# Soft mixture of a four-layer kernel: slot maxima spread once a batch and added by VectorE, four of the next batch's maxima moved behind the logits

### Which function is being tuned?

```python
xn = rms_norm(x, gamma_x)
se = rms_norm(slot_embeds, gamma_slot)            # 8 experts x 64 slots = 512 slots
logits = jnp.einsum('bsd,etd->bset', xn, se)
dispatch = jax.nn.softmax(logits, axis=1)         # over the 512 tokens, for each slot
slots = jnp.einsum('bsd,bset->betd', xn, dispatch)
h = jax.nn.gelu(slots @ w1, approximate=False)
processed = h @ w2
combine = jax.nn.softmax(logits.reshape(b, s, e * t), axis=-1)   # over the 512 slots, for each token
out = jnp.einsum('bnd,bsn->bsd', processed.reshape(b, e * t, d), combine)
```

### What does the change do?

The slot maxima of a batch are spread once over all partitions by one matmul (`spread_slot_top`), in the second logits bank, and ScalarE copies them to SBUF (`slot_top`). VectorE adds them to the logits of each tile (`below_slot_top`) instead of the four two-row matmuls; ScalarE takes the dispatch weights from that tile. In tiles 2 and 3 the slot part goes ahead of the token part. The slot maxima 2 and 3 of the next batch go behind the slot matmuls, and the split and the transposes of the maxima behind them.

```diff
 # VectorE
+        def below_token_top(s, u, i):
+            if i == 0:
+                dve.wait_ge(top_ok, 8 * s + 8)
+            upto(dve, turned_mm, 4 * s + i - 1)
+            nc.vector.tensor_scalar(shifted[:, i % 2, :], ps[:, BK_LOGIT + i % 2, :], top[:, u, T + i:T + i + 1],
+                                    None, ALU.subtract).then_inc(shifted_ok, 1)
+        def below_slot_top(s, i):
+            if i == 0:
+                dve.wait_ge(slot_top_ok, s + 1)
+            upto(dve, weight_ok, 4 * s + i - 1)
+            nc.vector.tensor_tensor(below_top[:, i % 2, :], ps[:, BK_LOGIT + i % 2, :], slot_top[:, :],
+                                    ALU.add).then_inc(below_ok, 1)
             for i in range(T):
                 if live(s):
                     dve.wait_ge(logit_mm, 4 * s + i + 1)
-                    (shift by the token's maximum)
+                    if i < 2:
+                        below_token_top(s, u, i)
+                        below_slot_top(s, i)
+                    else:
+                        below_slot_top(s, i)
+                        below_token_top(s, u, i)
...
                 if live(f) and i == 1:
                     top_unit(f, fu, 0)
-                if live(f) and i == 2:
-                    top_unit(f, fu, 1)
-                    top_unit(f, fu, 2)
-            if live(f):
-                top_unit(f, fu, 3)
-                (split of the slot maxima)
+            if live(f):
+                top_unit(f, fu, 1)
             if live(p):
                 dve.wait_ge(y_ok, 2 * p + 2)
                 take_moments(core, dve, ln_y, lambda t: y[:, t, :], p)
...
                         nc.vector.tensor_scalar(slot_in[:, t, :], wide(t)[:, 0:D], slot_rsum[:, t:t + 1], None,
                                                 ALU.mult).then_inc(slot_ok, 1)
-            if live(f):
+                    if live(f):
+                        top_unit(f, fu, 2 + j)
...
+            if live(f):
+                split_top(f, fu)
                 top_unit(f, fu, 4)
                 top_unit(f, fu, 5)
 # ScalarE
         def dispatch_weights(s, i):
-            act.wait_ge(rank_mm, 4 * s + i + 1)
+            act.wait_ge(below_ok, 4 * s + i + 1)
...
-            nc.scalar.activation(weight[:, i, :], ps[:, BK_LOGIT + i % 2, :], ACT.Exp).then_inc(weight_ok, 1)
+            nc.scalar.activation(weight[:, i, :], below_top[:, i % 2, :], ACT.Exp).then_inc(weight_ok, 1)
+        def keep_slot_top(f):
+            act.wait_ge(slot_top_mm, f + 1)
+            upto(act, below_ok, 4 * f)
+            nc.scalar.copy(slot_top[:, :], ps[:, BK_LOGIT + 1, :]).then_inc(slot_top_ok, 1)
...
                 nc.scalar.copy(top_row[...]).then_inc(row_ok, 1)
             if live(s):
                 load_table(ACT.Gelu, 2 * s + 1)
                 ... (two copies of the transposed slots)
+            if live(f):
+                keep_slot_top(f)
 # TensorE
         def logits(s, u, i):
             if i >= 2:
-                pe.wait_ge(weight_ok, 4 * s + i - 1)
+                pe.wait_ge(below_ok, 4 * s + i - 1)
-        def subtract_top(s, u, i):
-            (four a batch: ones x top_row, 2 rows, into the logits bank)
+        def spread_slot_top(f, fu):
+            pe.wait_ge(row_ok, f + 1)
+            nc.tensor.matmul(ps[:, BK_LOGIT + 1, :], ones[:, :], top_row[:, fu, :, :], start=True,
+                             stop=True).then_inc(slot_top_mm, 1)
                 for i in range(1, T):
                     logits(s, u, i)
-                    subtract_top(s, u, i - 1)
                     turn(s, i - 1)
...
-                    for k in ((0, 1), (2,), (3,))[i - 1] if live(f) else ():
-                        top_unit(f, k)
-                subtract_top(s, u, 3)
+                    if i == 1 and live(f):
+                        top_unit(f, 0)
+                        top_unit(f, 1)
                 for j in range(2):
                     if j == 1:
-                        if live(f):
-                            top_rows(f)
                         turn(s, 3)
                     ... (slot matmuls of half j)
                     last.then_inc(slot_mm, 1)
+                    if live(f):
+                        top_unit(f, 2 + j)
             if live(s):
                 for e in range(T):
                     if e == 2 and live(f):
-                        top_unit(f, 5)
+                        top_rows(f)
+                        top_unit(f, 4)
                     ... (transpose of slot tile e)
-            elif live(f):
+            if live(f):
                 top_unit(f, 5)
-            if live(f):
+                spread_slot_top(f, 1 - u)
                 top_unit(f, 6)
             if live(s):
                 pe.wait_ge(slotT_ok, 2 * s + 2)
                 for j in range(FF // P):
+                    if j == 1 and live(f):
+                        pe.wait_ge(slot_top_ok, f + 1)
```

More of the change, by code:

```diff
@@ L807, in causal_attention @@
         v_mm, v_ok = L.sem("v_mm"), L.sem("v_ok")
-        top_mm, top_ok, hi_ok, parts_ok = L.sem("top_mm"), L.sem("top_ok"), L.sem("hi_ok"), L.sem("parts_ok")
+        top_mm, top_ok, parts_ok = L.sem("top_mm"), L.sem("top_ok"), L.sem("parts_ok")
         row_mm, row_ok, row_in = L.sem("row_mm"), L.sem("row_ok"), L.sem("row_in")
@@ L959, in split_top @@
                     src = top[:, :, half * HH:half * HH + HH]
-                    nc.vector.tensor_scalar(top_parts[:, half, :, 0, :], src, -1.0, None, ALU.mult).then_inc(hi_ok, 1)
-                    dve.wait_ge(hi_ok, k + 1)
+                    nc.vector.tensor_scalar(top_parts[:, half, :, 0, :], src, -1.0, None, ALU.mult).then_inc(parts_ok, 1)
+                    dve.wait_ge(parts_ok, 2 * k + 1)
                     nc.vector.scalar_tensor_tensor(top_parts[:, half, :, 1, :], src, -1.0,
@@ L1307, in top_rows @@
                 def top_rows(b, half):
-                    pe.wait_ge(parts_ok, 2 * b + half + 1)
+                    pe.wait_ge(parts_ok, 2 * (2 * b + half + 1))
                     for t in range(T):
@@ L1414, in soft_mixture @@
     top_row = early.take([2, T, P], BF16, rows=2)
-    shifted = late.take([2, E_T])
+    shifted, below_top = late.take([2, E_T]), late.take([2, E_T])
+    slot_top = late.take([E_T])
     weight = late.take([2 * T, N])
@@ L1427, in soft_mixture @@
                                                     L.sem("tokenT_bf_ok"))
-    top_mm, top_ok, hi_ok, parts_ok = L.sem("top_mm"), L.sem("top_ok"), L.sem("hi_ok"), L.sem("parts_ok")
+    top_mm, top_ok, parts_ok = L.sem("top_mm"), L.sem("top_ok"), L.sem("parts_ok")
     row_mm, row_ok = L.sem("row_mm"), L.sem("row_ok")
-    logit_mm, shifted_ok, rank_mm, weight_ok = (L.sem("logit_mm"), L.sem("shifted_ok"), L.sem("rank_mm"),
-                                                L.sem("weight_ok"))
+    logit_mm, shifted_ok, below_ok, weight_ok = (L.sem("logit_mm"), L.sem("shifted_ok"), L.sem("below_ok"),
+                                                 L.sem("weight_ok"))
+    slot_top_mm, slot_top_ok = L.sem("slot_top_mm"), L.sem("slot_top_ok")
     turned_mm, combine_ok = L.sem("turned_mm"), L.sem("combine_ok")
@@ L1475, in top_unit, with split_top @@
             nc.vector.reduce_max(top[:, fu, i:i + 1], ps[:, BK_TOP + i % 2, :], AXX).then_inc(top_ok, 1)
+        def below_token_top(s, u, i):
[10 more added lines that the diff above has]
+                                    ALU.add).then_inc(below_ok, 1)
+        def split_top(f, fu):
+            dve.wait_ge(top_ok, 8 * f + 4)
+            upto(dve, row_mm, f)
+            nc.vector.tensor_scalar(top_parts[:, :, 0], top[:, fu, 0:T], -1.0, None,
+                                    ALU.mult).then_inc(parts_ok, 1)
+            dve.wait_ge(parts_ok, 2 * f + 1)
+            nc.vector.scalar_tensor_tensor(top_parts[:, :, 1], top[:, fu, 0:T], -1.0, top_parts[:, :, 0],
+                                           ALU.mult, ALU.subtract).then_inc(parts_ok, 1)
         def step(s, u):
@@ L1526, in step @@
                                                 ALU.mult).then_inc(slot_ok, 1)
+                    if live(f):
+                        top_unit(f, fu, 2 + j)
+            elif live(f):
+                top_unit(f, fu, 2)
+                top_unit(f, fu, 3)
             if live(f):
+                split_top(f, fu)
                 top_unit(f, fu, 4)
@@ L1658, in step @@
                 act.wait_ge(row_mm, f + 1)
-                upto(act, rank_mm, 4 * (f - 1))
+                upto(act, slot_top_mm, f - 1)
                 nc.scalar.copy(top_row[:, 1 - u, :, :], row_ps[0:2, 0:E_T].rearrange(
@@ L1668, in step @@
                                    ps[:, BK_T + j, 0:2 * P]).then_inc(slotT_ok, 1)
+            if live(f):
+                keep_slot_top(f)
+            if live(s):
                 upto(act, slot_out_mm, 2 * s)
@@ L1699, in logits, with turn @@
             if i >= 2:
-                pe.wait_ge(weight_ok, 4 * s + i - 1)
+                pe.wait_ge(below_ok, 4 * s + i - 1)
```

(19 more changed lines are left out.)

### What does the profiler show before the change?

How to read it: one execution, slowest core, us unless ns; L and a number is a source line. 1 busy time by engine, 2 the same in 40 slices (tenths; PEclk the granted TensorE clock), 3 DMA queues, 4 the chain that set the end, 5 groups by cost and what they waited for, 6 DMA issues and landing times.

```text
span 1395.5 us, 30107 instructions
## 1 busy us (share of the span) xinstructions
PE 1282.3 (92%) x10596; PEld 780.6 (56%) x10596; DVE 1115.4 (80%) x3149; ACT 832.8 (60%) x1540; POOL 642.7 (46%) x954
## 2 busy tenths in 40 slices
PE   4989899887879999999999999986999999999997
PEld 2656666665545454444555454433567667666674
DVE  5899998767788999999999998864677777777763
ACT  3444445555358888888888888764444444453543
POOL 3444544566545666666666666452222223222211
PEclk9999999999889999999999999997999999999999
DMA  6000000003223333333333333200000000000000
GB/s 192 27 1 1 1 1 1 3 8 107 79 65 102 108 109 108 110 107 108 109 112 110 112 110 103 64 3 1 1 8 16 9 8 16 9 8 16 9 16 16
DMA packets 61303, 73.03 MB, mean 52 GB/s; under 512 B 5540, under 2 KB 50020, under 8 KB 61156
## 3 DMA queue, kind: packets, MB, share of 16 engines
q1 hardware_dynamic: 61156, 71.13, 17.4%
HBM read 32.77 MB, written 29.36 MB: 45 GB/s over the span
## 4 chain that ended last, share of the span: by engine, by line
PE 72%; DVE 12%; issue 5%; DMA 4%; ACT 4%; POOL 3%; SPq 1%; POOLq 0%; DVEq 0%; ACTq 0%
PE ps L1273 9%; PE ps L1219 6%; PE ps L526 5%; PE ps L1765 4%; PE ps L1813 4%; PE ps L1803 4%; PE ps L1701 4%; PE ps L1791 4%; PE ps L1233 3%; DVE att_stacks L266 3%; PE ps L1714 3%; DMA att_prep<-att_prep 3%; PE ps L503 2%; PE ps L1346 2%; PE ps L513 2%
## 5 line engine op out<-in xcount | busy, mean ns | idle before, releaser
L1133 ACT ACTIVATE att_e<-ps 128x512 f32<-128x512 f32 x640 | 349.1, 602 | 63.5 <-PE ps L1219 58.9
L1085 POOL TENSOR_SCALAR_AFFINE_SELECT att_e<-att_e 128x512 f32<-128x512 f32 (+1 forms) x320 | 174.7, 547 | 205.7 <-ACT att_e L1133 194.7
L1219 PE MATMUL ps<-att_stacks 50*128 50x384 bf16 (+3 forms) x1024 | 215.3, 305 | 13.9 <-ACT att_e L1133 9.3
L1233 PE MATMUL ps<-att_stacks 48*128 48x384 bf16 (+3 forms) x1024 | 209.2, 305 | 8.1 <-DVE att_top L948 3.9
L1273 PE MATMUL ps<-att_e,att_v 128*32 128x256 f32 (+2 forms) x2560 | 207.6, 397 | 7.4 <-POOL att_e L1085 5.8
L945 DVE TENSOR_REDUCE att_top<-ps 128x2 f32<-128x1024 f32 x128 | 155.1, 1215 | 24.5 <-PE ps L1253 22.8
L1219 PEld LDWEIGHTS ps<-att_stacks 50*128 50x128 bf16 x1024 | 70.1, 95 | 164.2 <-issue 72.4
L947 DVE TENSOR_REDUCE att_top<-ps 128x2 f32<-128x768 f32 x128 | 121.6, 950 | 12.6 <-PE ps L1253 11.0
L1475 DVE TENSOR_REDUCE moe_top<-ps 128x1 f32<-128x512 f32 x128 | 84.4, 681 | 13.0 <-PE ps L1694 12.9
L1253 PEld LDWEIGHTS ps<-att_future_bf 64*128 64x128 bf16 x1280 | 73.8, 96 | 23.3 <-issue 1.3
L1253 PE MATMUL ps<-att_future_bf 64*128 64x128 bf16 (+1 forms) x1280 | 83.1, 206 | 0.0
(11 more groups left out here) (204 smaller groups left out, 2920.2 us busy)
## 6 DMA issues: line engine op xcount, KB each, us to landing
att_stacks<-att_laid_out SPq DMA_DIRECT2D x128, 192.0 KB
att_laid_out<-att_prep SPq DMA_DIRECT2D x32, 384.0 KB, 2.9
att_prep<-att_prep SPq DMA_DIRECT2D x64, 128.0 KB, 2.4
att_laid_out<-att_prep SPq DMA_DIRECT2D x32, 256.0 KB, 3.0
x<-in_x SPq DMA_DIRECT2D x16, 256.0 KB, 3.1
att_laid_out<-att_prep SPq DMA_DIRECT2D x32, 128.0 KB, 2.9
out<-x SPq DMA_DIRECT2D x16, 256.0 KB, 2.3
att_stacks<-att_top_row SPq DMA_DIRECT2D x64, 8.0 KB
```

What stands on the lines that cost most here:

```text
L1085: nc.gpsimd.affine_select(blocks, blocks, pattern, ALU.is_ge, 0.0, 0, -1).then_inc(causal_ok, 1)
L1133: nc.scalar.activation(e[:, j, i * N:i * N + N], ps[:, BK_SCORE + i, :], ACT.Exp, scale=DH ** -0.5).then_inc(exp_ok, 1)
L1219: last = nc.tensor.matmul(ps[:, BK_SCORE + i, c:c + N - tile * P], k_stack[rows, u, pair, tile * P:tile * P + P], q_stack[rows, u, pair, t ...
L1233: nc.tensor.matmul(top_bank(n, i)[:, c:c + (qt + 1) * P], q_stack[rows, u, head // 2, qt * P:qt * P + P], k_stack[rows, u, head // 2, 0:(q ...
```

### How long did it take before?

| | |
|---|---|
| Time, median of 3 runs | 1396.57 us (1396.56 to 1397.67) |
| Profiled execution: its own time / its span | 1397.29 us / 1395.5 us |
| Busy over the span: TensorE, VectorE, ScalarE, GpSimd | 92%, 80%, 60%, 46% |
| Mixture, 1204 to 1256 us: TensorE, VectorE, ScalarE busy of 52 us | 51.46, 37.60, 24.39 us |
| Granted TensorE clock in that stretch | 1.00 |
| 128x512 slot and token maxima (L1475) | 681 ns each |
| Shifts of the logits (L1495) | 749 ns each |

### What happened to the run time?

New time over old: 1.042, so slower.

| | before | after |
|---|---|---|
| Time, median of 4 runs | 1396.57 us (1394.44 to 1397.67) | 1453.12 us (1452.23 to 1466.27) |
| Ratio to before, 95% interval | | 1.042 (1.0387 to 1.0452) |
| Span of the profiled execution | 1395.5 us | 1450.5 us |
| Granted TensorE clock over the span | 0.971 | 0.946 |
| Mean time from batch to batch | 25.41 us | 29.41 us |

The granted clock is the share of TensorE's full clock that the trace shows. The last row is the spacing of the token transposes over 13 steady batches (before: 1006.41 to 1336.68 us, after: 1006.92 to 1389.21 us). The kernel became 56.6 us slower. 13 times 4.0 us are 52; in the profiled executions the mixture as a whole, from its first token transposes (961.93 and 959.56 us) to the end, takes 433.6 us before and 490.9 us after, 57.4 more, so the loss lies in it.

The account below looks back on a forecast made before the run. The prediction took TensorE to bound the mixture: 3.4 us lost less 1.2 gained is 2.2 us a batch, times 15 is 33, less about 1 for the last batch, so 1396.6 + 32 = 1428 us, range 1416 to 1437.

Parts of the forecast that it names:

- Direction: Whole kernel: slower by over 0.2%, chance 0.92; within 0.2%, 0.03; faster by over 0.2%, 0.05.
- TensorE sets the pace, and the slot matmuls start 1.1 to 1.2 us earlier: Mixture: TensorE hardly ever idle in a 25.4 us batch; fewer two-row products bring the slot matmuls forward 1.1 to 1.2 us.
- The slot matmuls' end: Mixture batch on TensorE: the slot matmuls end at about 1221.1 us instead of 1222.3 on the profile's clock.
- VectorE's four more operations at 0.68 us each: Mixture batch on VectorE: four more 128x512 operations, 0.68 us each, set against the removed two-row products.
- the third shift: Before the slot matmuls: VectorE's third shift, not TensorE, releases the last turn; no separate size given.
- From the slot matmuls' end to the hidden matmuls 5.3 us instead of 1.9: Mixture batch: divisions 0.95 us, maximum and split 1.1, row transposes 0.5, ScalarE's chain 2.7; together 5.3 instead of 1.9.
- The table load behind the row: ScalarE works in order, so the Gelu table load waits for the row copy; within ScalarE's 2.7 us.
- TensorE could fill under 1 us of the 5.3: Behind the slot matmuls: TensorE fills under 1 us of the stretch with maxima, the spread and slot transposes.
- Net 2.2 us a batch: Mixture: each batch takes 2.2 us longer, times 15 is 33 us; the last batch instead gains about 1.
- The other side, 1374 us: Mixture: row's chain stays hidden and 1.5 us a batch of removed matmul work come through, giving 1374 us.
- The row's chain: Behind the slot matmuls: in the 1374 us case, it stays hidden beneath the slot transposes and maxima.
- 3.4 lost less 1.2 gained: Mixture batch: 3.4 us lost behind the slot matmuls, 1.2 us gained by their earlier start; net 2.2 us.

### Why was the prediction wrong?

The main cause of the 56.6 us, shown: moving slot maxima 2 and 3, and with them the split and the row, behind the slot matmuls makes TensorE wait 2.1 to 2.6 us a batch (1.48 us, then 0.21 us, then 0.41 to 0.94 us) where it waited 0.27 us, and behind these waits its granted clock falls to half (1.2 of 2.4 GHz), in the changed kernel in all 15 batches. The kernel before with that move alone, without any addition on VectorE, took 1454.15 us against 1396.07. The changed kernel with the move undone took 1387.42. With useless matmuls in the waits, which keep the late schedule but also keep the clock at 1.00, it took 1420.94. So 24.9 us are the later start of the hidden matmuls (the matmuls of the Gelu layer), net of what the rest of the change saves, and 32.2 us the clock; the sum is 0.5 us over 56.6 because the kernel before had 1396.57 us beside the changed kernel and 1396.07 us beside the other runs. This split is the changed kernel's: with the move alone the late start cost 2.8 us a batch and the clock fell in 7 of 15 batches only.

Point by point:

- **Direction.** Forecast was slower, 1428 us, 1416 to 1437; measured 1453.12 us. The way was right; the size was not, and the measured time lies above the range.
- **TensorE sets the pace, and the slot matmuls start 1.1 to 1.2 us earlier.** Right: 6.41 us after the logits instead of 7.63, gained 1.22 us. The slot matmuls' end was put too late: forecast 11.4 us after the token transposes, measured 11.1 (1253.5 less 1242.43). The stretch of the slot matmuls took 4.22 us instead of 4.58: the row transposes (0.32 us) left it, which the forecast did not count, slot maximum 2 (0.22 us) came in, and its first half was 0.20 us shorter, for a reason that is not shown.
- **VectorE's four more operations at 0.68 us each.** Right: the additions (L1490) took 0.68 us in the batch shown, and the third shift released the last turn after 0.35 us of idle time. A wait of 0.50 us for VectorE's cast, behind the first addition, was not foreseen. With the additions but the maxima at their old places the kernel was 0.5% faster, 25.16 us a batch. On top of the moved maxima they saved only 1.0 us (1454.15 to 1453.12); the clock then fell in all 15 batches instead of 7.
- **From the slot matmuls' end to the hidden matmuls 5.3 us instead of 1.9.** Right: 5.18 us (1253.5 to 1258.68), of which VectorE's reciprocal to the split took 1.8 us, and ScalarE's row copy to the hidden matmuls 2.7. The table load behind the row was a true part of it: with the load ahead of the row the hidden matmuls started 1.1 us earlier, and the kernel took 1417.42 us, since the clock also fell in fewer batches (8 of 15). That TensorE could fill under 1 us of the 5.3 was wrong, but no term of the sum: it was busy for 2.9 us (0.55 to 1255.50 us, 2.35 from there to 1258.60).
- **Net 2.2 us a batch.** Slightly too much for what it counted: the start moved from 14.54 to 16.25 us after the transposes, 1.7 us, and at a full clock a batch took 27.13 us, 1.73 more than before. This alone gave 1420.94 us, inside the forecast range.
- **The other side, 1374 us.** The row's chain did not stay hidden. Nor would the 1.5 us a batch of removed matmul work have come through: with the maxima at their old places a batch took 0.25 us less than before, as TensorE's busy time fell by 0.95 us and its idle time rose by 0.71.
- **The step that failed: the sum took every matmul behind the waits at its duration of before.** It reached 2.2 us a batch as 3.4 lost less 1.2 gained. The forecast counted a wait as its own length and had no term for the clock. The hidden matmuls' stretch took 6.33 us instead of 3.72 in one batch and 5.36 in the one before it (1229.93 to 1235.29), at a granted clock of 0.50 and 0.53 for most of it; on average the clock adds 29.41 - 27.13 = 2.3 us a batch, more than the 1.7 us of later start. The rows of the kernel before, where TensorE's longest wait in the mixture batch was 0.27 us and the clock 1.00, could only price the case in which TensorE stays busy.

What stays open: which waits lower the clock. With the maxima moved alone, equal waits (1.48 and 1.22 us) came before hidden matmuls of 1.98 and of 3.52 us (four matmuls together); with the table load first, equal waits of 1.48 and 0.21 us came before 1.88 and 3.37 us. It is also open why the clock fell in every batch of the changed kernel and in about half of those of the other two.

### What carries over to other kernels?

Where TensorE is the pacing engine, a new wait can have two prices: its length, and the matmuls behind it at half clock. Work that is moved "behind" a stage of the pacing engine is free only if nothing of the same batch waits for it; here a row of two partitions stood ahead of a table load in ScalarE's in-order list, and the table load stood ahead of the next matmuls. When a change joins a saving and a reordering, time them apart: here the first alone gave 0.5%, the second alone cost 4%.

### What did the runs show of the hardware?

- In the changed kernel the granted clock fell behind waits of 1.48 us and less. It did not fall at once: in one batch the first wait ended at 1226.83 us, and the clock was still 0.96 from 1228.00 to 1229.93 and 0.53 behind that, so most of the loss shows in the hidden matmuls and not in the line that waited. In the next batch it fell before the second wait, and that wait was shorter, 0.53 us instead of 0.94.
- Equal waits did not always have the same effect: with the maxima moved alone, the clock was 1.00 and 0.54 in turn in the hidden matmuls of successive batches.
- Unused work made the kernel faster: 11 bf16 matmuls of 512 columns a batch, in waits that were there anyway, took it from 1453.12 to 1420.94 us.
- The table load on ScalarE took 1.28 us, and the next activation started 0.02 us behind it (1257.87 to 1257.89). The Trainium skill, "ScalarE: Activation LUTs", What ACT_TABLE_LOAD costs, has 1283 ns for the load, which agrees, and some 1380 ns of drain on top, which this trace does not show behind the load; the measurement decides.
